# Turning a row of softmax maxima by DMA instead of by TensorE, and moving the second step's projections

**Profiler page.** The page is one execution under the profiler, slowest core; times in us unless marked ns, Lnnn a source line. Parts: engine busy times, 40 slices in busy tenths (PEclk is TensorE's granted clock), DMA queues, the critical chain, the costliest instruction groups (busy, mean ns, idle before and its releaser), DMA issues.

```text
span 375.4 us, 7791 instructions
## 1 busy us (share of the span) xinstructions
PE 357.8 (95%) x2824; PEld 263.3 (70%) x2824; DVE 298.5 (80%) x796; ACT 239.6 (64%) x467; POOL 226.4 (60%) x371
## 2 busy tenths in 40 slices
PE   0999799999999999999999999999999999999996
PEld 0587667777777777777777777777777777656784
DVE  5947758888888887778788888888888888698995
ACT  1722646666666666666666666666666666795881
POOL 5010767877666666666666666666666666831541
PEclk9975989999999999999999999999999999999999
DMA  7300000001000000010000000120000000210011
GB/s 219 98 2 0 0 3 3 1 2 56 30 2 3 0 2 2 2 58 30 0 2 1 2 2 1 58 87 0 2 2 0 3 2 0 70 44 2 19 38 56
DMA packets 11321, 8.44 MB, mean 22 GB/s; under 512 B 1514, under 2 KB 9876, under 8 KB 11284
## 3 DMA queue, kind: packets, MB, share of 16 engines
q1 hardware_dynamic: 11140, 7.89, 6.8%
q10 hardware_dynamic: 144, 0.07, 0.1%
HBM read 4.54 MB, written 1.05 MB: 15 GB/s over the span
## 4 chain that ended last, share of the span: by engine, by line
PE 86%; ACT 4%; POOL 3%; DVE 3%; DMA 1%; issue 1%; SPq 0%; DVEq 0%; POOLq 0%
PE st L808 21%; PE st L832 18%; PE by L781 8%; PE st L796 6%; PE bq L787 6%; PE by L840 5%; PE by L818 4%; PE by L839 3%; PE st L987 2%; PE st L981 2%; PE st L982 2%; PE be L824 2%; PE be L818 2%; DMA yT<-in_L_attn_x_dram 1%; DVE yT L566 1%
## 5 line engine op out<-in xcount | busy, mean ns | idle before, releaser
L444 ACT ACTIVATE PR<-st 128x512 f32<-128x512 f32 (+1 forms) x192 | 87.2, 530 | 35.1 <-PE st L808 35.1
L322 POOL TENSOR_SCALAR_AFFINE_SELECT PR<-PR 128x256 f32<-128x256 f32 x128 | 49.3, 408 | 86.4 <-ACT PR L444 86.4
L832 PE MATMUL st<-PR,VS 128*64 128x256 f32 (+3 forms) x512 | 76.2, 440 | 0.0
L832 PEld LDWEIGHTS st<-PR,VS 128*64 128x64 f32 x512 | 38.8, 139 | 45.4 <-issue 36.0
L326 POOL TENSOR_TENSOR PS<-PR 128x384 f32<-128x384 f32 x64 | 64.4, 1007 | 5.3
L423 ACT ACTIVATE QH<-by 128x512 fp32r<-128x512 f32 x32 | 19.2, 601 | 61.9 <-PE by L781 61.9
L638 DVE TENSOR_TENSOR scratch<-by,rden 128x512 f32<-128x512 f32 x32 | 22.1, 692 | 43.6 <-ACT rden L453 43.6
L332 POOL TENSOR_TENSOR PS<-PS,PR 128x256 f32<-128x256 f32 x64 | 47.7, 745 | 5.0
L808 PE MATMUL st<-QH,KH 64*128 64x512 f32 (+3 forms) x256 | 44.1, 339 | 0.1
L628 DVE CUSTOM_DVE_ANT_0 be<-be,neg_qk 128x384 f32<-128x384 f32 (+2 forms) x96 | 42.0, 465 | 0.7 <-PE bq L818 0.7
L334 POOL TENSOR_TENSOR PS<-PS,PR 128x128 f32<-128x128 f32 x64 | 39.4, 616 | 5.0
(11 more groups left out here) (239 smaller groups left out, 848.5 us busy)
## 6 DMA issues: line engine op xcount, KB each, us to landing
w_qk<-w_later SPq DMA_DIRECT2D x3, 512.0 KB, 3.4
yT<-in_L_attn_x_dram SPq DMA_DIRECT2D x4, 256.0 KB, 3.9
yT<-in_L_attn_w_kv_up_dram SPq DMA_DIRECT2D x4, 256.0 KB, 7.4
w_v<-w_later SPq DMA_DIRECT2D x3, 256.0 KB, 2.5
yT<-in_L_attn_w_q_dram SPq DMA_DIRECT2D x1, 512.0 KB, 7.8
w_later<-in_L_attn_w_out_dram SPq DMA_DIRECT2D x1, 512.0 KB
PR<-in_L_attn_x_dram SPq DMA_DIRECT2D x2, 256.0 KB, 3.1
VS<-in_L_attn_x_dram SPq DMA_DIRECT2D x2, 256.0 KB, 4.1
```

The costliest lines, as they stand in the source:

```text
L322: nc.gpsimd.affine_select(out=blocks, in_=blocks, compare_op=ALU.is_ge, fill=0.0, base=0, pattern=[[0, 2], [1, P]], channel_multiplier=-1) ...
L444: nc.scalar.activation(PR[i][h][:, c0:c0 + w], st[h][bank_n][:, 0:w], ACT.Exp).then_inc(a_e, 1)
L832: last = mm(bl[h * DH:(h + 1) * DH, P * j:T], VS[s][:, j, i * P + h * DH:i * P + (h + 1) * DH], PR[i][h][:, c0:c0 + w], start=j == 0, stop ...
```

**Starting point.**

| what | value |
|---|---|
| time, median of 3 runs | 374.64 us (373.45 to 377.0) |
| profiled execution: its time, its span | 377.44 us, 375.4 us |
| PE / PEld busy | 357.8 us (95%) / 263.3 us (70%) |
| DVE / ACT / POOL busy | 298.5 (80%) / 239.6 (64%) / 226.4 us (60%) |
| mean granted TensorE clock | 0.977 |
| chain that ended last | PE 86%, ACT 4%, POOL 3%, DVE 3%, DMA 1% |
| DMA queues | 6.8% of 16 engines' span |

**Task.**

```python
xn = _layernorm(x)
kv = (xn @ w_kv_down) @ w_kv_up          # k, v
q = xn @ w_q
att = einsum('bqhd,bkhd->bhqk', q, k) * HEAD_SIZE ** -0.5
att = softmax(where(causal, att, -inf))  # needs the maximum over k of each query
y = einsum('bhqk,bkhd->bqhd', att, v)
x = x + y.reshape(Bx, Tx, HD) @ w_out + ffn(xn)
```

**Patch.**

`mx` becomes two small tiles, used in turn, in which each query's partition holds four words (one per block of 128 queries) for each head. Two DMA transfers a unit move 128 runs of four words each into one partition of `mrow`, so that query 128 j + p lies at word 4 p + j. TensorE reads the row with a stride of four words. The turning matmuls and ScalarE's copy are gone. The third round of maxima uses banks `by` and `bd` instead of `bd` and `be` (not for unit 0), and the denominators go into `be` instead of `by`, but for the last two units. In step 1 alone, the projections come ahead of the denominators, the values' first; the waits follow. The loads of later weights stand between the turns in SyncE's queue.

```diff
-        mx = sb("mx", [P, TT, DH + 1], F32R)
+        mx = [sb(f"mx{i}", [P, 2, TT], F32R) for i in range(2)]
...
+        row_of_maxima = mrow[:].rearrange("r (p j) -> r j p", j=TT)
...
-        ROUNDS_X = (((by, bd), ((0, 3),)), ((be, bq), ((0, 2), (384, 0))), ((bd, be), ((0, 1),)))
+        ROUNDS_X = (((by, bd), ((0, 3),)), ((be, bq), ((0, 2), (384, 0))), ((by, bd), ((0, 1),)))
+        FIRST_X = ROUNDS_X[0:2] + (((bd, be), ((0, 1),)),)
+
+        def den_bank(u):
+            return be if u < UNITS - 2 else by
...
+            def turn(u):
+
+                if u > 0:
+                    sp.wait_ge(s_st, 6 * u)
+                for h in range(2):
+                    sp.wait_ge(v_x, 6 * u + 5 + h)
+                    sp.dma_start(mrow[h * DH:h * DH + 1, :].bitcast(F32).rearrange("o (p j) -> o p j", j=TT),
+                                 mx[u % 2][:, h, :].bitcast(F32)).then_inc(d_m[u % 2], 16)
+
+            for u in range(UNITS):
+                turn(u)
...
-            def max_rows(u):
-                act.wait_ge(s_m, u + 1)
-                nc.scalar.activation(mrow[0:DH + 1, :], be[0:DH + 1, :], ACT.Copy).then_inc(a_m, 1)
...
-                            scalar=-3.0e38, op0=ALU.add, op1=ALU.max, accum_out=mx[:, j, h * DH:h * DH + 1])
+                            scalar=-3.0e38, op0=ALU.add, op1=ALU.max, accum_out=mx[u % 2][:, h, j:j + 1])
...
+                    if left is minus and j == 0:
+                        pe.wait_ge(d_m[u % 2], 32 * (u // 2 + 1))
                     for h in range(2):
-                        last = mm(st[h][bank_n][:, c0:c0 + w], left[HALF[h], kk], right[HALF[h], T - w:T],
-                                  start=n == 0, stop=n == 3)
+                        moved = row_of_maxima[HALF[h], j:TT, :] if left is minus else right[HALF[h], T - w:T]
+                        last = mm(st[h][bank_n][:, c0:c0 + w], left[HALF[h], kk], moved, start=n == 0, stop=n == 3)
...
-            def turn_max():
-                for j in range(TT):
-                    last = mm(be[0:DH + 1, j * P:(j + 1) * P], mx[:, j, :], ident_r[:], start=True, stop=True)
-                last.then_inc(s_m, 1)
...
-                    max_round(1 - i, 0)
-                pe.wait_ge(a_m, u + 1)
+                    pe.wait_ge(v_x, 6 * u + 6)
+                    max_round(u + 1, 0)
...
-                    pe.wait_ge(v_x, 6 * (u + 1) + 3)
-                    max_round(1 - i, 2)
+                    pe.wait_ge(v_x, 6 * (u + 1) + 2)
+                    max_round(u + 1, 2)
+
+                def whole_array():
+
+                    def queries_keys():
+                        if kf == 0:
+                            pe.wait_ge(d_wqk, 16 * rf)
+                        pe.wait_ge(v_x, 6 * (u + 1) + 5)
+                        project_q(kf)
+                        project_k(kf)
+
+                    def values():
+                        if kn == 0:
+                            pe.wait_ge(d_wv, 16 * rn)
+                        pe.wait_ge(a_e, 6 * u + 3)
+                        project_v(kn)
+
+                    if u == 1:
+                        values()
+                    if far:
+                        queries_keys()
+                    if more and u != 1:
+                        values()
+
+                if u == 1:
+                    whole_array()
 
                 if prev:
                     pe.wait_ge(g_s, 2 * u)
-                    if not more:
-                        pe.wait_ge(v_r, u - 1)
-                    denominators(1 - i)
+                    if more:
+                        pe.wait_ge(v_x, 6 * (u + 1) + 3)
+                    denominators(u - 1)
                     pe.wait_ge(a_e, 6 * u + 4)
                     for j in range(TT):
                         pv(kp, j)
 
-                if far:
-                    if kf == 0:
-                        pe.wait_ge(d_wqk, 16 * rf)
-                    if prev:
-                        pe.wait_ge(v_r, u)
-                    pe.wait_ge(v_x, 6 * (u + 1) + 4)
-                    project_q(kf)
-                    project_k(kf)
-                if more:
-                    pe.wait_ge(v_x, 6 * (u + 1) + 6)
-                    turn_max()
-                if more:
-                    if kn == 0:
-                        pe.wait_ge(d_wv, 16 * rn)
-                    pe.wait_ge(a_e, 6 * u + 3)
-                    project_v(kn)
+                if u != 1:
+                    whole_array()
```

More of the change, by code:

```diff
@@ L174, in attention_and_experts @@
         v_turn, g_turn = sem("v_turn"), sem("g_turn")
-        s_m, a_m = sem("s_m"), sem("a_m")
+        d_m = [sem(f"d_m{i}") for i in range(2)]
         s_st, a_e = sem("s_st"), sem("a_e")
@@ L247, in _ @@
             sp.dma_start(b2_sb[b2_low, :], b2).then_inc(d_late, 16)
[L248 to L258, removed]
+            def turn(u):
[7 more added lines that the diff above has]
+                turn(u)
+                r = (u + 2) // ROUND
+                if r < ROUNDS and u % ROUND == ROUND - 2:
+                    sp.wait_ge(v_fold, 6)
+                    sp.wait_ge(s_k, ROUND * r)
+                    sp.dma_start(w_qk[:].bitcast(F32), w_later[:, 2 * (r - 1):2 * r, 0:4, :].bitcast(F32)).then_inc(d_wqk, 16)
+                if r < ROUNDS and u % ROUND == ROUND - 1:
+                    sp.wait_ge(s_v, ROUND * r)
+                    sp.dma_start(w_v[:].bitcast(F32), w_later[:, 2 * (r - 1):2 * r, 4:6, :].bitcast(F32)).then_inc(d_wv, 16)
+                if u == ROUND * (ROUNDS - 1):
+                    sp.wait_ge(d_wqk, 16 * (ROUNDS - 1))
+                    sp.wait_ge(d_wv, 16 * (ROUNDS - 1))
+                    sp.dma_start(wout_sb.rearrange("p (r c) -> p r c", c=C),
+                                 w_out.rearrange("(r p) c -> p r c", p=P)).then_inc(d_late, 16)
             sp.wait_ge(s_l, UNITS - 1)
@@ L299, in _ @@
                 nc.gpsimd.memset(order[:, e:e + 1], float(E - e))
-            nc.gpsimd.memset(mx[:].bitcast(F32), 0.0)
             nc.gpsimd.tensor_copy(ident_r[:], ident[:])
@@ L450, in reciprocal @@
                     act.wait_ge(v_r2, u)
-                nc.scalar.activation(rden[:], by[:], ACT.Ln).then_inc(a_r, 1)
+                nc.scalar.activation(rden[:], den_bank(u)[:], ACT.Ln).then_inc(a_r, 1)
                 act.wait_ge(a_r, 2 * u + 1)
@@ L457, in step @@
                 exps(u, i)
-                if prev:
+                if u == 1:
+                    values(u + 1, (k + 1) % ROUND)
+                elif prev:
                     reciprocal(u - 1)
@@ L462, in step @@
                     high_keys_of(u + 2, i)
-                if more:
-                    max_rows(u + 1)
-                if more:
+                if u == 1:
+                    reciprocal(u - 1)
+                elif more:
                     values(u + 1, (k + 1) % ROUND)
@@ L472, in _ @@
             high_keys_of(1, 1)
-            max_rows(0)
             for k in range(HEAD):
@@ L620, in maxima @@
             def maxima(u, n):
-                banks, parts = ROUNDS_X[n]
+                banks, parts = (ROUNDS_X if u else FIRST_X)[n]
                 dve.wait_ge(s_x, 3 * u + n + 1)
+                if n == 0 and u > 1:
+                    dve.wait_ge(d_m[u % 2], 32 * (u // 2))
                 dve.sem_inc(v_turn, 1)
@@ L637, in invert @@
                     dve.wait_ge(v_n, u)
-                nc.vector.tensor_tensor(scratch[:], by[:], rden[:], ALU.mult).then_inc(v_r, 1)
+                nc.vector.tensor_tensor(scratch[:], den_bank(u)[:], rden[:], ALU.mult).then_inc(v_r, 1)
             def invert_more(u):
@@ L656, in step @@
                     maxima(u + 1, 2)
+                if u == 1:
+                    low_queries_of(u + 2, i)
+                    low_keys_of(u + 2, i)
                 if norm:
@@ L661, in step @@
                     normalise(u - 1, 2 * (r if k else r - 1) + kp % 2, kp // 2)
-                if far:
+                if far and u != 1:
                     low_queries_of(u + 2, i)
@@ L800, in _, with score_tile @@
             HALF = (slice(0, DH), slice(DH, P))
-            def score_tile(i, j, bank_n, c0, signal):
+            def score_tile(u, j, bank_n, c0, signal):
+                i = u % 2
                 w = T - P * j
@@ L806, in score_tile, with max_round @@
                     kk = slice(0, P) if left is minus else k
+                    if left is minus and j == 0:
+                        pe.wait_ge(d_m[u % 2], 32 * (u // 2 + 1))
                     for h in range(2):
-                        last = mm(st[h][bank_n][:, c0:c0 + w], left[HALF[h], kk], right[HALF[h], T - w:T],
-                                  start=n == 0, stop=n == 3)
+                        moved = row_of_maxima[HALF[h], j:TT, :] if left is minus else right[HALF[h], T - w:T]
+                        last = mm(st[h][bank_n][:, c0:c0 + w], left[HALF[h], kk], moved, start=n == 0, stop=n == 3)
                         if n == 3 and signal:
```

(43 more changed lines are left out.)

**Effect.**

| | before | changed |
|---|---|---|
| time, median | 374.04 us (372.74 to 377.0, 4 runs) | 385.25 us (384.74 to 387.27, 4 runs) |
| profiled execution: its time, its span | 377.44 us, 375.4 us | 385.32 us, 383.3 us |
| PE busy | 357.8 us (95%) | 364.3 us (95%) |
| ACT busy | 239.6 us (64%) | 226.5 us (59%) |

The account below looks back on a forecast made before the run. The prediction took TensorE to bound the kernel from about 50 us on. It summed 4.7 us for turns plus 3.3 us for the second step less 1.1 us of waits to 6.9 us saved: 367.5 us, range 363.5 to 381.

Parts of the forecast that it names:

- the likeliest case: TensorE's strided read of the row of maxima adds no time; kernel at 367.5 us; faster by over 1% had chance 0.58.
- 4.7 us for the turns: In each TensorE step, dropping four turning matmuls returns 0.15 of their 0.24 us, 4.7 us saved.
- 3.3 us for step 1: In the second step, projections fill TensorE's 1.8 us idle for GpSimd and avoid most of 1.7 us of lower clock.
- 1.1 us for waits: Lost early: 0.5 us for transfers of the first two units, 0.6 us in step 0 for a maximum in the projections' bank.
- strongest rival: TensorE reads every fourth word at half rate: 0.5 us more a unit, some 16 us, about 382 us; slower-by-over-1% chance 0.25.

**Why the prediction was wrong.**

**The main cause.** TensorE reads the moving row of maxima at half its rate when it reads it with a stride of four words. At the full clock a pair of matmuls of 512 columns holds TensorE for 0.44 us in place of 0.23, and the four pairs of a unit for 1.11 us in place of 0.63. That is 0.48 us in each of 32 units, 15.4 us in all. Removing the stride alone from the changed kernel, with the transfers and the new use of the banks kept, brought it from 385.25 to 369.56 us. Putting the strided read alone into the kernel before, without any transfer, brought that from 376.13 to 389.40 us, and its steps from 9.16 to 9.68 us. TensorE is busy in every stretch of the steps, so every such 0.48 us is in the time.

**The step that failed** is the choice of the likeliest case: the sum, 4.7 us for the turns plus 3.3 us for step 1 less 1.1 us for waits, charged nothing for the strided read. The prediction had the cost as its strongest rival, with about the right size (0.5 us a unit against 0.48 measured; a time of 382 us against 385.25). Its own numbers give a little more than it wrote: 374.64 less 6.9 is 367.7 and not 367.5 us, and 16 us on top of that is about 384. It gave slower by over 1% a chance of 0.25, and the range ended at 381 us, below the rival's own time. No row of before had a strided moving operand, so the traces did not favour the cheap case, and the forecast of a gain rested on that case alone.

**The turn's gain.** The prediction said that not all of the 0.24 us of the turning matmuls would come back, because the next step's first matmuls need queries and keys that are ready only just in time, and put it at 0.15 us a step. The time fits and the size was near: without the stride the step took 8.98 us against 9.16, 0.18 us. In the changed kernel the first matmul of the next step starts 0.33 us behind the last values' matmul, where it was 0.21 before. ScalarE's keys end at 165.74 and VectorE's queries at 165.77 us, and TensorE starts at 165.87, 0.10 us behind them; before, it started 0.27 us behind them. ScalarE is the one that the trace names for most steps. From the timeline of the changed kernel, and the row of waits of TensorE's weight loads (us in total, times, longest):

```profile
165.08 0.69 DVE L632 TENSOR_TENSOR QL<-by,QH 128x512 fp32r<-128x512 f32 x1
165.14 0.60 ACT L448 ACTIVATE KH<-bq 128x512 fp32r<-128x512 f32 x1
```

```profile
PEld by L845 <- ACT KH L448: 7.0, 29, 0.5
```

No run moved the keys alone, so which of the two holds the step is not shown.

**The transfers.** The prediction held that 5.5 us of slack hides transfers that land in 1.9 to 4 us, with 0.5 us lost in the first units. (The page of before also has loads that took 7.4 and 7.8 us.) The turning transfers landed in 1.8 to 3.1 us, median 2.0, and no matmul reading the row waited: the loss was nil. The wait of step 0 for a maximum in the projections' bank, put at 0.6 us, was 0.74 us in the changed kernel:

```profile
39.07 0.50 PE L804 MATMUL by<-xh,w_qk 128*128 128x512 f32 x1 [0.74 <-DVE mx L648]
```

**The second step.** The prediction gave the new order of step 1, with the projections ahead of the denominators, 3.3 us: 1.8 us of idle time filled, and most of 1.7 us of lower clock. With only that order undone the kernel took 385.69 us against 385.25, no difference that the runs can tell. By the traces it is worth 0.77 us in step 1 and loses 0.60 us in step 2. The term was mis-sized because the profiled execution of before was one with a fall of the clock in step 1: TensorE had idled 1.80 us, the granted clock was 0.57 from 47 to 51 us, the product with the values took 4.02 us, and the step 13.07 us. The three other kernels that have the old order of step 1, all with the cost of the stride on top, took 10.4 to 11.1 us for it, at a granted clock of 1.00 from 42 to 52 us.

Those 0.17 us are the order's worth in a kernel with the strided read. Without the stride it can be estimated: before, step 1 took 13.07 us, or 11.38 without the 1.69 us that the product took too long, 2.2 us above a late step of 9.16. Read without the stride, the changed kernel took 9.49 and 9.42 us for steps 1 and 2, together 0.9 us above late steps of 8.98. That makes about 1.3 us, an estimate that no run tests; it is under half of 3.3.

**What the clock adds to a comparison.** The fall in step 1 is not the whole spread between executions, which for the kernel before goes from 372.7 to 377.7 us. The clock also rises at different times in step 0. The changed kernel read without the stride had a granted clock of 1.00 from 32 us on, a step 0 of 6.60 us, and a mean of 0.991; the changed kernel itself had 0.50 until 36 us, a step 0 of 9.08 us, no fall in step 1, and a mean of 0.981. Of the seven runs of the kernel before timed beside the unstrided one, two took 372.9 us at a mean of 0.989 to 0.991, and five 376.0 to 377.3 us at 0.975 to 0.981. The two fast ones fit an early rise; neither was profiled, so this is not shown.

**The sum without the stride.** The changed kernel read without the stride took 369.56 us, 7.0 us less than the 376.53 us of before beside it. The forecast gain was 6.9 us. That the two agree is partly luck. Two of its four runs were at 0.991 (367.00 and 367.29 us) and only two of seven of before. Runs at like mean clocks differ by less, 4.7 to 5.9 us. The turns' term came out at 0.18 us a step in place of 0.15, and the second step's, by the estimate above, at less than half.

**What to carry to other kernels.**

On an engine that sets the step, a layout made for a cheap transfer is paid for by every read of it: here 0.24 us saved by moving a turn to DMA cost 0.48 us in the four matmul pairs that read the result. Look for an access form that no row of the profile has, measure it alone first, and let the range reach the time of that case. When a forecast uses a clock fall or a long wait of one early step, look at several executions: here the fall lengthened one product by 1.7 us in the profile of before and is in none of the six other profiles. Compare runs at like mean clocks where the difference sought is a few us.

**What the runs showed of the hardware.**

**A strided moving operand.** With 4-byte words (fp32r, two matmuls of 64 rows side by side), TensorE at a granted clock of 1.00, the 2.4 GHz level, takes 512 columns in 0.23 us without a stride, in 0.44 us with a stride of four words, and in 0.43 us with one of two, read from a row twice as wide (385.0 us for that kernel). A stride of 8 bytes is hardly better than one of 16. The Trainium skill's page SBUF — State Buffer (section Door 1: The DMA port swizzle) says that repeated accesses to the same 16-byte line run at full bandwidth, that at least two hits a line are needed, and gives four fp32 words as the stride that is free. Here a stride of two words, with two hits in each line, costs as much as one of four; the measurement decides, and for this read by TensorE neither stride is free at the full clock.

**It costs almost nothing at the lower clock.** In the first unit of the changed kernel the granted clock is 0.50 between 33.5 and 35 us, the 1.2 GHz level, and the same strided pair takes 0.46 us (34.25 to 34.71) where the pair without a stride beside it takes 0.42 us (33.83 to 34.25):

```profile
33.83 0.66 PE L835 MATMUL st<-QH,KL 64*128 64x512 f32 x2
34.25 0.68 PE L835 MATMUL st<-mrow,minus 64*128 64x512 f32 x2
34.71 0.50 PE L845 MATMUL be<-KH,QH 64*128 64x384 f32 x1
```

The strided row goes through at 1.1 to 1.2 columns a ns at either clock (512 columns in 0.46 and in 0.44 us); the row without a stride goes from 1.2 to 2.2 when the clock doubles. The Trainium skill's page TensorE: Matmul & The Clock Gate (section Part 1: The HAM clock gate) names 1.2 and 2.4 GHz as the clock's cold and warm levels; the durations of 0.42 and 0.23 us agree with them.

**ScalarE pays too.** A copy of 65 by 512 words from PSUM took 0.58 us when it wrote without a stride and 1.08 us when it wrote with one of four words (the kernel before, with its copy writing the row in the interleaved order).

**Small transfers.** 64 transfers of 128 runs of 16 bytes each, from 128 partitions into one, landed in 2.0 us (median, 1.8 to 3.1) in the changed kernel, and TensorE's neighbouring matmuls kept their rate (0.23 us for a pair of 512 columns).
